# Convolution stage of a decoder layer: block 0's products placed behind a one-step fold, and the fold's three parts turned by accumulating transposes

## The diff under test

Six things change in `convolution`, and nothing elsewhere:

1. The fold on DVE is one addition of 1024 elements a partition (two halves stay in `acc`); the second addition (L1034) goes. The fold waits until PE has turned the head before (`acc_turned`), since `acc` has one buffer.
2. POOL's fifth addition (L859) goes, with its wait.
3. PE turns three parts per block (slot 5 and both halves of `acc`) into the same columns of `out_bank`, as accumulating transposes: 12 instructions in place of four.
4. On DVE, products of block 0 of the next head stand directly behind the fold, ahead of `out_rows` and what follows; the mean and variance of mid stand at the end of the step beside those of `out_rows`.
5. The spreads (ACT) and the guess (DVE) move from the end of a step into the next one: spreads behind `kv_hi`, guess behind products of block 1.
6. SP loads `mid_rows` one step earlier, behind the context's load and behind a wait for `mid_normed` of the head that had the buffer.

```diff
@@ SP
-                if front:
-                    h = sp.snap(front.n)
-                    ge(sp, S["mid_normed"], front.n - 1)
-                    sp.dma_start(mid_rows[front.parity][:], mid_v[bass.ds(h * P, P), :]).then_inc(mid_loaded[front.parity], 16)
...
                     sp.dma_start(ctx_rows[:], src).then_inc(S["ctx_loaded"], 16)
+                    ge(sp, S["mid_normed"], early.n - 1)
+                    sp.dma_start(mid_rows[early.parity][:], mid_v[bass.ds(h * P, P), :]).then_inc(mid_loaded[early.parity], 16)
@@ POOL
-                    pool.wait_ge(S["half_summed"], tail.n * 5 + 4)
-                    pool.tensor_tensor(t[:, :, 5 * P:6 * P], t[:, :, 5 * P:6 * P], acc[:, :, 0:P],
-                                       ALU.add).then_inc(S["half_summed"], 1)
@@ ACT
+                if split or out:
+                    spreads(split, out)
                 if front:
                     act.wait_ge(S["ctx_turned"], front.n + 1)
...
-                if front or tail:
-                    spreads(step, front, tail)
@@ DVE
                 if conv:
                     products(conv, 1)
+                if split or out:
+                    guess(step, conv, last)
...
-                if front:
-                    norm_mean_var(front, 0)
                 if conv:
                     dve.wait_ge(S["terms_done"], conv.n * 4 + 4)
-                    ge(dve, S["half_summed"], conv.n * 5)
+                    ge(dve, S["acc_turned"], conv.n)
                     t = terms[conv.parity][:]
-                    dve.tensor_tensor(acc[:], t[:, :, 0:2 * P], t[:, :, 2 * P:4 * P], ALU.add).then_inc(S["acc_folded"], 1)
-                    dve.wait_ge(S["acc_folded"], conv.n + 1)
-                    dve.tensor_tensor(acc[:, :, 0:P], acc[:, :, 0:P], acc[:, :, P:2 * P], ALU.add).then_inc(S["acc_done"], 1)
+                    dve.tensor_tensor(acc[:], t[:, :, 0:2 * P], t[:, :, 2 * P:4 * P], ALU.add).then_inc(S["acc_done"], 1)
+                if split:
+                    products(split, 0)
...
+                if front:
+                    norm_mean_var(front, 0)
                 if tail:
                     norm_mean_var(tail, 1)
-                if split:
-                    products(split, 0)
-                if front or tail:
-                    guess(step, split, out)
@@ PE
-                    pe.wait_ge(S["half_summed"], tail.n * 5 + 5)
+                    pe.wait_ge(S["half_summed"], tail.n * 4 + 4)
+                    pe.wait_ge(S["acc_done"], tail.n + 1)
                     ge(pe, S["out_done"], tail.n)
+
                     for k in range(KT):
-                        ins = pe.transpose(out_bank[:, k * P:(k + 1) * P], terms[tail.parity][:, k, 5 * P:6 * P], ident[:])
+                        t = terms[tail.parity][:, k]
+                        for n, rows in enumerate((t[:, 5 * P:6 * P], acc[:, k, 0:P], acc[:, k, P:2 * P])):
+                            ins = pe.matmul(out_bank[:, k * P:(k + 1) * P], rows, ident[:], start=(n == 0), stop=(n == 2), is_transpose=True)
                     ins.then_inc(S["acc_turned"], 1)
```

More of the change, by code:

```diff
@@ L787, in convolution @@
                  "ctx_turned", "kT_out", "mid_normed", "mid_turned", "qT_out", "pairs_done", "squares_done", "kv_hi_done", "kv_lo_done",
-                 "conv_done", "terms_done", "half_summed", "acc_folded", "acc_done", "acc_turned", "out_done", "out_normed",
+                 "conv_done", "terms_done", "half_summed", "acc_done", "acc_turned", "out_done", "out_normed",
                  "z_turned", "z_hi_done", "z_lo_done", "logits_done", "logits_out", "out_stored", "z_stored",
@@ L854, in body @@
                         if j >= 2:
-                            pool.wait_ge(S["half_summed"], tail.n * 5 + j)
+                            pool.wait_ge(S["half_summed"], tail.n * 4 + j)
                         pool.tensor_tensor(t[:, :, a * P:(a + 1) * P], t[:, :, a * P:(a + 1) * P],
                                            t[:, :, b * P:(b + 1) * P], ALU.add).then_inc(S["half_summed"], 1)
-                    pool.wait_ge(S["half_summed"], tail.n * 5 + 4)
-                    pool.tensor_tensor(t[:, :, 5 * P:6 * P], t[:, :, 5 * P:6 * P], acc[:, :, 0:P],
-                                       ALU.add).then_inc(S["half_summed"], 1)
                 if split:
@@ L886, in newton, with spreads @@
                 ins.then_inc(S["shift_done"], 1)
-            def spreads(step, front, tail):
-                if front:
-                    act.wait_ge(stats_chain[0], front.n * 2 + 2)
-                if tail:
-                    act.wait_ge(stats_chain[1], tail.n * 2 + 2)
+            def spreads(split, out):
+                if split:
+                    act.wait_ge(stats_chain[0], split.n * 2 + 2)
+                if out:
+                    act.wait_ge(stats_chain[1], out.n * 2 + 2)
                 act.activation(half_var[:], mean_var[:, :, 1], ACT.Identity, bias=minus_half_eps[:], scale=-0.5)
@@ L972, in norm_mean_var, with guess @@
                 dve.bn_aggr(mean_var[:, w, :], stats[:, w, :]).then_inc(stats_chain[w], 1)
-            def guess(step, split, out):
-                if split:
[L977 to L980, removed]
+            def guess(step, conv, last):
+                if conv:
+                    dve.wait_ge(S["mid_normed"], conv.n + 1)
+                if last:
+                    dve.wait_ge(S["out_normed"], last.n + 1)
+                dve.wait_ge(S["spread_done"], step.n + 2)
                 dve.reciprocal(rstd[:], spread[:]).then_inc(S["guess_done"], 1)
@@ L1013, in body @@
             def body(step):
-                front, split, conv, tail, out = (step.head(d) for d in (2, 1, 0, -1, -2))
+                front, split, conv, tail, out, last = (step.head(d) for d in (2, 1, 0, -1, -2, -3))
                 if conv:
                     products(conv, 1)
+                if split or out:
+                    guess(step, conv, last)
                 if front:
```

## The program it belongs to

```python
k_ = v_ = ctx.reshape(B, H, 8, L); q_ = layernorm(x).reshape(B, H, 8, L)
kv = jnp.einsum('bhil,bhjl->bijhl', k_, v_)
y = irfft(rfft(kv, n=2L) * rfft(ssm_kernel, n=2L), n=2L)[..., :L]
out = y + kv * D[None, None, None, :, None]
out = jnp.einsum('bijhl,bhil->bjhl', out, q_)
x = x + out
```

## Where the time went without the edit

| what | value |
|---|---|
| median of three runs | 2663.52 us (2662.64 to 2666.98) |
| profiled execution: its own time | 2667.22 us |
| profiled execution: span from first to last instruction | 2665.5 us |
| mean granted TensorE clock over the span | 0.981 |
| busy over the span: PE, DVE, ACT, POOL | 93%, 42%, 43%, 28% |

### Profiler output for the unedited kernel

One profiled execution on the slowest core, in us unless ns is written; L12 is line 12 of the kernel. 1 busy time (PEld: TensorE's weight loads), 2 busy tenths in 40 slices (PEclk: granted clock), 3 DMA queues, 4 the chain that ended last, 5 costly groups with the idle time before them and its releaser, 6 DMA issues.

```text
span 2665.5 us, 42352 instructions
## 1 busy us (share of the span) xinstructions
PE 2491.2 (93%) x14600; PEld 2104.9 (79%) x14600; DVE 1121.0 (42%) x2009; ACT 1136.7 (43%) x2836; POOL 753.0 (28%) x707
## 2 busy tenths in 40 slices
PE   6999999999968888885999999999999999999998
PEld 5778787878757777784788888888888888888887
DVE  4555555555549888884422112211221122121221
ACT  3676667676756666663422222222222222222222
POOL 2444444444328888883000000000650000000000
PEclk8999999999979999997999999999999999999999
DMA  6575757575724454444421011110331011101100
GB/s 145 84 124 89 125 85 125 86 124 88 113 79 128 154 153 151 150 150 151 141 92 64 24 40 64 63 54 10 123 115 64 1 63 64 63 4 60 63 16 16
DMA packets 129939, 233.64 MB, mean 88 GB/s; under 512 B 12312, under 2 KB 20792, under 8 KB 129824
## 3 DMA queue, kind: packets, MB, share of 16 engines
q1 hardware_dynamic: 125104, 223.12, 34.2%
q0 software_dynamic: 2560, 8.39, 0.9%
q10 hardware_dynamic: 2160, 0.53, 0.1%
HBM read 131.18 MB, written 50.50 MB: 68 GB/s over the span
## 4 chain that ended last, share of the span: by engine, by line
PE 52%; DMA 0%; DVE 0%; ACT 0%; SPq 0%; issue 0%; DVEq 0%; ACTq 0%
PE moe_bank L744 17%; PE moe_bank L745 17%; PE moe_bank L746 17%; DMA w_stage<-in_w 0%; DVE w_lo L1376 0%; ACT L1320 0%; SPq L1243 0%; SPq L1247 0%; DVE x_rows L1407 0%; ACT w_hi L1306 0%; DVE h_lo L1390 0%; SPq L1235 0%; ACT hid L1320 0%; ACT h_hi L1324 0%; DVE tile_sum L1339 0%
## 5 line engine op out<-in xcount | busy, mean ns | idle before, releaser
L1390 DVE TENSOR_TENSOR h_lo<-hid,h_hi 128x512 fp32r<-128x512 f32 x256 | 183.4, 716 | 1080.7 <-ACT h_hi L1324 1080.7
L1320 ACT ACTIVATE hid<-moe_bank,b_cols 128x512 f32<-128x512 f32 x256 | 176.6, 690 | 1026.7 <-PE moe_bank L746 1026.7
L744 PE MATMUL moe_bank<-z_hi,w_hi 128*128 128x512 f32 x1024 | 399.7, 390 | 3.0 <-DVE w_lo L1376 3.0
L744 PE MATMUL moe_bank<-w_hi,h_hi 128*128 128x512 f32 x1024 | 399.0, 390 | 2.1 <-DVE h_lo L1390 2.1
L745 PE MATMUL moe_bank<-z_lo,w_hi 128*128 128x512 f32 x1024 | 399.3, 390 | 0.0
L746 PE MATMUL moe_bank<-z_hi,w_lo 128*128 128x512 f32 x1024 | 399.1, 390 | 0.0
L746 PE MATMUL moe_bank<-w_hi,h_lo 128*128 128x512 f32 x1024 | 398.9, 390 | 0.0
L745 PE MATMUL moe_bank<-w_lo,h_hi 128*128 128x512 f32 x1024 | 398.8, 389 | 0.0
L744 PE MATMUL conv_y<-kv_hi,taps_hi 128*128 128x320 f32 (+1 forms) x640 | 202.5, 316 | 78.5 <-DVE terms L999 54.4
L744 PEld LDWEIGHTS moe_bank<-z_hi,w_hi 128*128 128x128 f32 x1024 | 192.9, 188 | 43.1 <-issue 3.0
L744 PEld LDWEIGHTS moe_bank<-w_hi,h_hi 128*128 128x128 f32 x1024 | 192.5, 188 | 42.8 <-DVE h_lo L1390 2.8
(11 more groups left out here) (180 smaller groups left out, 4715.3 us busy)
## 6 DMA issues: line engine op xcount, KB each, us to landing
q_stack<-r_hi SPq DMA_DIRECT2D x64, 256.0 KB, 5.1
k_stack<-r_hi SPq DMA_DIRECT2D x64, 256.0 KB, 6.2
z_hi<-zT_d SPq DMA_DIRECT2D x16, 1024.0 KB, 7.7
z_lo<-zT_d SPq DMA_DIRECT2D x16, 1024.0 KB, 9.7
x_rows<-x_d SPq DMA_DIRECT2D x16, 1024.0 KB, 8.5
x_in<-in_x SPq DMA_DIRECT2D x16, 512.0 KB, 4.7
q_stack<-r_lo SPq DMA_DIRECT2D x32, 256.0 KB, 6.8
k_stack<-r_lo SPq DMA_DIRECT2D x32, 256.0 KB, 7.6
```

Of the source, the lines that this page charges most:

```text
L744: pe.matmul(out, lhs[0], rhs[0], start=first, stop=False)
L1320: act.activation(hid[:, j % 2, :], h_bank[j % 4][:], ACT.Gelu_apprx_tanh, bias=b1_cols[:, e, j:j + 1]).then_inc(h_bank_free, 1)
L1390: dve.tensor_tensor(h_lo[:, j % 2, :], hid[:, j % 2, :], h_hi[:, j % 2, :].bitcast(F32), ALU.subtract).then_inc(h_low, 1)
```

## Expected

No engine was full; POOL's loop (13.64 us) and the mid loop (13.5) set the pace. A period of 11.9, 1.74 less over 31 intervals, gains 54 us: 2663.5 to 2609.5, range 2600 to 2632.

## On the chip

The edit saved 1.6% of the run time.

The changed kernel takes 2618.78 us (median, 2618.42 to 2622.41), the kernel before 2663.08 beside it: ratio 0.9835, interval 0.9818 to 0.9852. Its profiled execution takes 2622.41 (span 2620.7), against 2667.22. First and last fold now stand at 799.13 and 1184.18, 385.05 for the 31 intervals in place of 423.68: 12.42 a step, where 11.9 was forecast and 13.67 was the earlier trace rows. That is 38.6 of the 44.8 between the two spans. The first expert matmul, at 1217.30 in place of 1258.47, comes 41.2 earlier, as the first fold already comes 1.9 earlier and the way behind the last one is 0.7 shorter. The other 3.6 lie in `experts`, which the change does not touch: the granted clock of the first ten us from that matmul on is 0.85 where it was 0.77, and of the next ten 1.00 where it was 0.83. Why is not shown.

The account below looks back on a forecast made before the run.

Parts of the forecast that it names:

- POOL's loop: Fold end behind kv_lo, second addition, POOL's additions, kv_lo: the whole period of 13.64 us, forecast to fall to 11.68.
- the mid loop: DVE's wait for mid_rows, loaded by SP behind the zT stores: would alone hold 13.5 us; the change removes it.
- PE's waits follow from these loops: PE's waits, 1.80 us before convolve 2 and 0.71 before convolve 0, were said to come from POOL's and mid's loops.
- PE needs 11.67, twelve turns 1.31: PE's work per step: 10.80 us plus eight new transposes at 0.109 each, 0.87; all twelve take 1.31.
- The rival of slow transposes: Accumulating transposes on PE at half pace, 0.218 us each: period 13.0, gain 20, 2643.5 us; chance 0.07.
- the Trainium skill's 275 ns: One 128 x 128 transpose on PE; taken as a pace, twelve cost 3.3 us, PE needs 13.7, no gain.
- ACT: no cost: ACT's 3.2 us wait for mean and variance is filled by some two us with kv_hi moved ahead; no cost.
- Taps come late next: The taps_lo load for the next convolve 0: period 12.2 us at median landing 5.2, 11.7 at 4.7; about 4.8 expected.
- four loops of 11.7: POOL 11.68, PE 11.67, DVE 11.3, taps 11.0 to 12.2 us, without slack for each other's jitter; period taken as 11.9.
- the taps rival: Late taps loads bound the step: period 12.3 to 12.5 us, gain 39, time 2625; chance 0.18.
- Slower by the clock: PE's run of 20 turned blocks lowers the clock: 11.4 us more per slow step, 2781 with half slow; chance 0.04.
- the ends, nothing in sum: Behind the last fold, additions of 0.7 and 1.2 us go and eight slow transposes, 1.7, come: nothing in sum.

## Looking back

### Why the prediction was right, and where a step failed

- *POOL's loop and the mid loop bind together, and either alone is worth at most 0.1 a step*: shown for mid (no change); with POOL's side cut most folds come 0.2 closer and the time gains nothing. *PE's waits follow from these loops* was a step that failed: there was a third loop, products 0, convolve 2 and 3, products 3, fold, `out_rows` to the means, products 0 again, 13.43 with both others cut (no fifth addition, mid early). The shorter fold takes the second addition's 0.7 from it, and it is this loop that stands at 12.76 when products 0 come last. The move of products 0 behind the fold, which the prediction treated as one more saving, takes the rest: 12.42 with the loads late, 11.62 with taps and context first.
- *PE needs 11.67, twelve turns 1.31*: 11.62 with PE full, and 1.31. The rival of slow transposes is out; so is the Trainium skill's 275 ns (TensorE: Matmul & The Clock Gate, Part 4) taken as a pace, as 12 turns in 1.31 us show.
- *ACT: no cost* holds only because `kv_hi` moved ahead of the wait: undone, 38 us are lost, some of them probably by the lower clock. The prediction saw the move and priced it at nothing, but not the loop through ACT, 13.2, that products 0 ahead of the means would have closed without it.
- *Taps come late next*: the landing was 4.8 as taken, and PE waited for the taps in nine of some 24 steps, 7.5 us in all. The term that was mis-sized is the step from four loops of 11.7 to **11.9**. It allowed 0.2 for jitter, and left out the load of the context, which stands behind the taps in the same queue, takes 6.3 to its turn and is due only one convolve 0 later: 9.6 us in 16 steps. Period 12.42 in place of 11.9, 0.52 x 31 = 16 us, is what is missing; one step at 1.2 GHz holds 5 of them. The period is thus the one of the taps rival (12.3 to 12.5), by late loads as that rival had it, with the context waited for more often than the taps. The range was wide enough to hold both cases. That the time came out 6 us nearer to the forecast than the rival's 2625 is luck: *the ends, nothing in sum*, measured 6, of which 3.6 lie in `experts`.
- *Slower by the clock*: a fall did come, in one step, behind 20 turns and a wait of 2.36 for the taps. With the taps first, PE turned 20 blocks in each step at a granted clock of 1.00 from 850 to 1150 us, and the two runs without the fifth addition have falls with 12 turns in a row and waits of 2.55 elsewhere in the step. So the longer run of turns did not lower the clock by itself. The Trainium skill (TensorE: Matmul & The Clock Gate, Part 4) states that transposes do not count as busy for the clock gate; by that the longer run of turns would speak for a fall, and the trace with the taps first shows none.

The rows also show how the late loads set the period. A turn of ctx is followed by the rest of PE's step up to the turn of q, that by `qT`, products 0, `out_rows` and `zT_lo`, that by the stores and the issue of the context two steps on, and that by its landing and its turn. In the step above: 915.05 to 925.38 on PE, then up to the end of `zT_lo` on DVE at 930.48, to the issue at 933.49, and to the turn at 939.78.

```profile
929.81 0.67 DVE L1041 TENSOR_TENSOR zT_lo<-conv_bank,zT_hi 128x512 fp32r<-128x512 f32 x1
```

The sum, 10.33 + 5.10 + 3.01 + 6.29 = 24.73, spans two steps, 12.37 each (24.9 as a mean of 20 steps, 12.45). So a loop over two steps, with PE's 10.3 in it, holds the period in most steps. Leaving out eight turns takes 0.87 from it, 0.43 a step, and 0.39 were measured; with `res_rows` behind the context the issue comes 0.6 earlier and the landing takes 0.75 more, and nothing is left. What stays open is what lengthens that landing.

### What to carry to other kernels

When no engine is full, write down every loop that closes on itself, by its instructions and latencies, before pricing an edit: here three loops stood between 13.4 and 13.64, and cutting one or two of them gave between 7 us lost and 4 us gained. Then ask which new loop the edit itself closes: with all three cut but ACT's order left as it was, a fourth of 13.2 left a gain of 9 us; with that order changed too it was 44. When a step gets shorter, check each load against its new due time, all loads of a queue and not only the one that is late first, and put loads whose condition is met early ahead of stores whose data come last: that alone gave another 22 us.

### What the runs showed of the hardware that was not expected

Work taken from POOL made the kernel before slower (ratio 1.0026 with mid early): most folds came closer by 0.2, but PE's wait before convolve 2 went from 1.8 to 2.55, and in seven of the 31 intervals of either run the granted clock fell below 1.00, at 1.2 to 4.3 us a time for those of 14.7 us or more. In the kernel before, with the wait at 1.8, it did so in three, none of them between 842 and 1182 us.

So a change that shortens the loops can cost the clock. That the length of one wait decides is not shown: with spreads and guess at the end no wait of PE is longer than 1.1 from 850 to 1150 us and yet ten intervals have a granted clock of 0.87, while with products 0 last a wait of 1.0 in every step goes with 1.00 throughout.
